# Two attentions and two normalisations on one core: the loop's tables laid out anew, and a scaling moved from VectorE to Pool

## The diff under test

The tables of the loop's three slots are laid out anew on TensorE, ScalarE and VectorE: many stages go to another head, and the projection of the next batch's B0 goes from head 14 of slot A to head 4 of slot B0 (and, at the loop's entry, out of the last starting slot; the last step keeps it, in a table named "last A"). Part 2 of first_block, the scaling of the outer output, is left out on VectorE everywhere; Pool does it, in scale_context, ahead of its addition to x. Left out below: the same removal of part 2 from the starting tables and the first slot behind the loop, and slots_of in place of SLOTS on VectorE.

```diff
@@ -98,7 +98,7 @@
-                  (11, "shift0", "B0", 0, "Y"), (13, "project", "B0", 1, "Y"), (14, "turn0", "A", 3, "X")],
+                  (11, "shift0", "B0", 0, "Y"), (14, "turn0", "A", 3, "X")],
...
-    "B0": [(2, "shift1", "B0", 0, "Y"), (3, "mix", "B", -1, "X"), (4, "route", "A", 1, "Y"), (7, "turn1", "A", 3, "X"),
-           (7, "values", "A", 4, "Y"), (11, "shift0", "B1", 0, "Y"), (15, "turn0", "B0", 0, "X")],
-    "B1": [(2, "shift1", "B1", 0, "Y"), (3, "project", "B1", 1, "Y"), (6, "turn1", "B0", 0, "X"),
-           (7, "values", "B0", 1, "Y"), (10, "norm2", "B", -1, "X"), (10, "shift0", "A", 4, "Y"),
-           (11, "context", "B0", 0, "X"), (15, "turn0", "B1", 0, "X")],
-    "A": [(2, "shift1", "A", 4, "Y"), (2, "norm_x", "A", 5, "X"), (6, "project", "A", 5, "Y"),
-          (6, "turn1", "B1", 0, "X"), (7, "values", "B1", 1, "Y"), (10, "shift0", "B0", 1, "Y"),
-          (11, "norm1", "A", 2, "Y"), (12, "context", "B1", 0, "X"), (14, "project", "B0", 2, "Y"),
-          (15, "turn0", "A", 4, "X")],
+    "B0": [(2, "shift1", "B0", 0, "Y"), (3, "mix", "B", -1, "X"), (4, "project", "B0", 1, "Y"), (6, "route", "A", 1, "Y"),
+           (7, "turn1", "A", 3, "X"), (8, "values", "A", 4, "Y"), (11, "shift0", "B1", 0, "Y"), (15, "turn0", "B0", 0, "X")],
+    "B1": [(2, "shift1", "B1", 0, "Y"), (4, "project", "B1", 1, "Y"), (6, "turn1", "B0", 0, "X"),
+           (7, "values", "B0", 1, "Y"), (9, "norm2", "B", -1, "X"), (11, "shift0", "A", 4, "Y"),
+           (12, "context", "B0", 0, "X"), (15, "turn0", "B1", 0, "X")],
+    "A": [(2, "shift1", "A", 4, "Y"), (3, "norm_x", "A", 5, "X"), (6, "project", "A", 5, "Y"),
+          (7, "turn1", "B1", 0, "X"), (8, "values", "B1", 1, "Y"), (10, "shift0", "B0", 1, "Y"), (11, "context", "B1", 0, "X"),
+          (12, "norm1", "A", 2, "Y"), (15, "turn0", "A", 4, "X")],
 }
+TENSOR_WORK["last A"] = TENSOR_WORK["A"] + [(14, "project", "B0", 2, "Y")]
...
+
+
+def slots_of(k):
+
+    return SLOTS[:2] + (("last A",) + SLOTS[2][1:],) if known(k) and k == TAIL_STEP - 1 else SLOTS
...
 
+            def scale_context(k, off):
+                b = k + off
+                pool.wait_ge(inv_std["a"], b + 1)
+                alone(pool, passed["pool"])
+                for q in range(QT):
+                    pool.tensor_scalar(t1[:, q * 128:(q + 1) * 128], context[:, q, :], st["a"][1][:, q, 0:1], st["a"][2][:, q:q + 1],
+                                       ALU.subtract, ALU.mult).then_inc(an, 1)
+
             def add_to_x(k, off):
+                scale_context(k, off)
                 b = k + off
                 pool.wait_ge(an, NA * b + 7)
                 alone(pool, passed["pool"])
...
-                              (10, save_heads, "A", 3, 0), (14, save_qk, "B0", 1, 0), (14, save_qk, "B0", 1, 1), (15, save_qk, "B0", 1, 2)],
+                              (10, save_heads, "A", 3, 0)],
...
-                "B0": [(2, save_shift, "B0", 0, 1), (3, send_shift, "B0", 0, 1), (2, save_heads, "A", 3, 1), (6, scale_inner, 2), (10, save_v, "A", 4),
-                       (11, save_shift, "B1", 0, 0), (12, send_shift, "B1", 0, 0), (10, save_heads, "B0", 0, 0), (12, route_exp, 1)],
-                "B1": [(2, save_shift, "B1", 0, 1), (3, send_shift, "B1", 0, 1), (2, save_heads, "B0", 0, 1), (5, save_qk, "B1", 1, 0),
-                       (5, save_qk, "B1", 1, 1), (6, save_qk, "B1", 1, 2), (7, save_v, "B0", 1), (11, save_norm2, -1),
-                       (11, save_shift, "A", 4, 0), (12, send_shift, "A", 4, 0), (12, save_context, "B0", 0), (10, save_heads, "B1", 0, 0)],
-                "A": [(3, save_shift, "A", 4, 1), (4, send_shift, "A", 4, 1), (3, save_norm_x, 5), (2, save_heads, "B1", 0, 1),
-                      (6, save_qk, "A", 5, 0), (6, save_qk, "A", 5, 1), (7, save_qk, "A", 5, 2), (9, save_v, "B1", 1),
-                      (10, save_shift, "B0", 1, 0), (11, send_shift, "B0", 1, 0), (12, save_norm1, 2), (10, save_heads, "A", 4, 0),
-                      (13, save_context, "B1", 0), (14, save_qk, "B0", 2, 0), (14, save_qk, "B0", 2, 1),
-                      (15, save_qk, "B0", 2, 2)],
+                "B0": [(2, save_shift, "B0", 0, 1), (2, save_heads, "A", 3, 1), (3, send_shift, "B0", 0, 1), (5, save_qk, "B0", 1, 0), (5, save_qk, "B0", 1, 1),
+                       (6, save_qk, "B0", 1, 2), (8, scale_inner, 2), (9, save_v, "A", 4), (10, save_heads, "B0", 0, 0),
+                       (11, save_shift, "B1", 0, 0), (12, send_shift, "B1", 0, 0), (12, route_exp, 1)],
+                "B1": [(2, save_shift, "B1", 0, 1), (2, save_heads, "B0", 0, 1), (3, send_shift, "B1", 0, 1), (5, save_qk, "B1", 1, 0),
+                       (5, save_qk, "B1", 1, 1), (6, save_qk, "B1", 1, 2), (8, save_v, "B0", 1), (9, save_heads, "B1", 0, 0), (10, save_norm2, -1),
+                       (11, save_shift, "A", 4, 0), (12, send_shift, "A", 4, 0), (12, save_context, "B0", 0)],
+                "A": [(2, save_shift, "A", 4, 1), (2, save_heads, "B1", 0, 1), (3, send_shift, "A", 4, 1), (4, save_norm_x, 5),
+                      (6, save_qk, "A", 5, 0), (6, save_qk, "A", 5, 1), (7, save_qk, "A", 5, 2), (8, save_v, "B1", 1),
+                      (10, save_heads, "A", 4, 0), (10, save_shift, "B0", 1, 0), (11, send_shift, "B0", 1, 0), (12, save_context, "B1", 0), (13, save_norm1, 2)],
             }
 
+            WORK["last A"] = WORK["A"] + [(14, save_qk, "B0", 2, 0), (14, save_qk, "B0", 2, 1), (15, save_qk, "B0", 2, 2)]
             def step(k):
-                for slot in SLOTS:
+                for slot in slots_of(k):
                     run_slot(k, *slot)
...
                     stats(an, base, 0, lambda q: context[:, q, :], "a")
                 elif part == 1:
                     aggregate(an, base, 2, "a")
-                elif part == 2:
-                    scale_to(an, b, "a", tile_of(t1), lambda q: context[:, q, :])
                 elif part == 3:
                     stats(an, base, 8, tile_at(xs, b), "y")
...
-                + [(h, first_block, 3, n) for n, h in enumerate((9, 11, 13))],
+                + [(h, first_block, 3, n) for n, h in ((0, 9), (1, 11))],
                 "B1": [(0, make_shift, "B1", 0, 1, 1), (2, normalise, "B0", 0, 0), (6, invert_sums, "B0", 0, 1), (7, make_shift, "A", 4, 0, 0),
                        (7, normalise, "B0", 0, 1), (7, make_shift, "A", 4, 0, 1), (15, invert_sums, "B1", 0, 0), (15, make_shift, "A", 4, 1, 0)]
                 + [(h, second_block, -1, 2 + n) for n, h in enumerate((1, 3, 6))]
                 + [(h, first_block, 3, 3 + n) for n, h in enumerate((9, 10, 14))],
-                "A": [(0, make_shift, "A", 4, 1, 1), (0, normalise, "B1", 0, 0), (7, invert_sums, "B1", 0, 1), (8, make_shift, "B0", 1, 0, 0),
+                **{name: [(0, make_shift, "A", 4, 1, 1), (0, normalise, "B1", 0, 0), (7, invert_sums, "B1", 0, 1), (8, make_shift, "B0", 1, 0, 0),
                       (7, normalise, "B1", 0, 1), (8, make_shift, "B0", 1, 0, 1), (15, invert_sums, "A", 4, 0), (15, make_shift, "B0", 1, 1, 0)]
-                + [(h, norm_x, 6, n) for n, h in enumerate((2, 4, 10))],
```

More of the change, by code:

```diff
@@ L1279, in _ @@
                 "attend A1": [(0, normalise, "A", 0, 0), (7, invert_sums, "A", 0, 1), (8, normalise, "A", 0, 1), (8, make_shift, "A", 2, 0, 0), (8, make_shift, "A", 2, 0, 1)]
-                + [(h, first_block, 0, n) for n, h in enumerate((8, 8, 9, 11, 11, 12))] + [(13, norm_x, 4, 0), (14, norm_x, 4, 1)]
+                + [(h, first_block, 0, n) for n, h in ((0, 8), (1, 8), (3, 11), (4, 11), (5, 12))] + [(13, norm_x, 4, 0), (14, norm_x, 4, 1)]
                 + [(15, make_shift, "A", 2, 1, 0), (15, make_shift, "A", 2, 1, 1), (15, invert_sums, "A", 1, 0)],
                 "attend A2": [(0, normalise, "A", 1, 0), (5, norm_x, 4, 2), (7, invert_sums, "A", 1, 1), (8, make_shift, "A", 3, 0, 0), (8, make_shift, "A", 3, 0, 1),
-                              (8, normalise, "A", 1, 1)] + [(h, first_block, 1, n) for n, h in enumerate((9, 9, 11, 12, 13, 14))]
+                              (8, normalise, "A", 1, 1)] + [(h, first_block, 1, n) for n, h in ((0, 9), (1, 9), (3, 12), (4, 13), (5, 14))]
                 + [(15, make_shift, "A", 3, 1, 0), (15, make_shift, "A", 3, 1, 1), (15, invert_sums, "A", 2, 0)],
@@ L1287, in _ @@
                 + [(h, route, 0, n) for n, h in enumerate((9, 10, 11, 13, 13, 14))]
-                + [(h, first_block, 2, n) for n, h in enumerate((9, 10, 12, 13, 14, 15))]
+                + [(h, first_block, 2, n) for n, h in ((0, 9), (1, 10), (3, 13), (4, 14), (5, 15))]
                 + [(15, make_shift, "B0", 0, 1, 0), (15, invert_sums, "A", 3, 0)],
@@ L1326, in _ @@
                 + [(h, first_block, 3, 3 + n) for n, h in enumerate((9, 10, 14))],
-                "A": [(0, make_shift, "A", 4, 1, 1), (0, normalise, "B1", 0, 0), (7, invert_sums, "B1", 0, 1), (8, make_shift, "B0", 1, 0, 0),
```

(5 more changed lines are left out.)

## The program it belongs to

```python
def _layernorm(x, axis=-1, eps=1e-05):
    m = jnp.mean(x, axis=axis, keepdims=True)
    v = jnp.var(x, axis=axis, keepdims=True)
    return (x - m) / jnp.sqrt(v + eps)

# _L0_attn_ref(x): q, k, v = x @ Wq.T, x @ Wk.T, x @ Wv.T in 16 heads of 8
attn = jax.nn.softmax(energy / jnp.sqrt(jnp.float32(D)), axis=-1)
out = jnp.einsum('bhqk,bkhd->bqhd', attn, v).reshape(B, S, D)

# _L0_ffn_ref(x): n1 = _ln(x, ln1_g, ln1_b); two attentions m on n1, mixed by mha_probs
mha_probs = jax.nn.softmax(jnp.mean(n1, axis=1) @ mha_rw + mha_rb, axis=-1)
x = x + jnp.einsum('mbtd,bm->btd', mha_out, mha_probs)
n2 = _ln(x, ln2_g, ln2_b)
# two of eight experts for each batch, chosen by the mean of n2
h = jax.nn.gelu(jnp.einsum('btd,bkdf->bktf', n2, sw1), approximate=False)
eo = jnp.einsum('bktf,bkfd->bktd', h, sw2)
return x + jnp.einsum('bktd,bk->btd', eo, topk_p)

x = L0_attn_x
x = x + _layernorm(_L0_attn_ref(_layernorm(x, axis=-1), ...), axis=-1)
x = x + _layernorm(_L0_ffn_ref(_layernorm(x, axis=-1), ...), axis=-1)
```

## The kernel as it stood

| | before |
|---|---|
| time, median of 3 runs | 898.33 us (897.93 to 900.52) |
| the profiled execution | 898.59 us, its span 896.8 us |
| busy, share of the span: TensorE | 802.6 us, 89% |
| VectorE | 719.0 us, 80% |
| ScalarE | 627.9 us, 70% |
| Pool (GpSimd) | 264.4 us, 29% |
| row maxima (VectorE), x768 | 507.0 us busy, 116.1 us of waits before them |
| exponentials (ScalarE), x768 | 441.8 us busy, 186.3 us of waits before them |
| one step of the loop, from the second reciprocal of slot A at 400.41 us to the next at 448.54 us | 48.1 us |
| in that step, from the outer aggregate (ends 421.10 us) to the next write to context (427.43 us) | 6.3 us |

### One profiled run, no edit

The page is one execution under the profiler, slowest core; times in us unless marked ns, Lnnn a source line. Parts: engine busy times, 40 slices in busy tenths (PEclk is TensorE's granted clock), DMA queues, the critical chain, the costliest instruction groups (busy, mean ns, idle before and its releaser), DMA issues.

```text
span 896.8 us, 24902 instructions
## 1 busy us (share of the span) xinstructions
PE 802.6 (89%) x7652; PEld 529.9 (59%) x7652; DVE 719.0 (80%) x1857; ACT 627.9 (70%) x1386; POOL 264.4 (29%) x420
## 2 busy tenths in 40 slices
PE   4788679999999999999999999999999999998995
PEld 2355446656565665656565656566665666655884
DVE  6777677898989898888889898988888877883776
ACT  4366556777777877777777777787777777777651
POOL 4223342333232323232333333232222322100233
PEclk9899898999999999999999999999999999999998
DMA  6621352222322222222232222322222432300011
GB/s 179 108 55 34 76 147 87 80 76 67 89 65 77 74 73 84 65 77 77 65 89 65 73 79 68 88 65 79 76 72 71 84 72 63 84 26 4 13 41 41
DMA packets 57086, 65.25 MB, mean 73 GB/s; under 512 B 6179, under 2 KB 50852, under 8 KB 52516
## 3 DMA queue, kind: packets, MB, share of 16 engines
q1 hardware_dynamic: 55300, 63.74, 26.5%
q10 hardware_dynamic: 1728, 0.79, 0.4%
HBM read 42.69 MB, written 20.97 MB: 71 GB/s over the span
## 4 chain that ended last, share of the span: by engine, by line
PE 60%; issue 8%; DVE 7%; ACT 6%; POOL 2%; DVEq 1%; DMA 1%; ACTq 1%; POOLq 0%
PE o_ps L764 18%; PE e_ps L746 16%; PE s_ps L736 12%; PE miscY L684 4%; PE miscY L690 2%; DVE u L1161 2%; ACT probs L863 2%; PE miscX L659 2%; PE miscX L724 1%; PE miscY L671 1%; DVE rowmax L1099 1%; DVE shift L1117 1%; DMA qs<-shiftrow 1%; ACT shiftrow L876 1%; PE miscX L715 1%
## 5 line engine op out<-in xcount | busy, mean ns | idle before, releaser
L1099 DVE TENSOR_REDUCE rowmax<-s_ps 128x2 f32<-128x512 f32 x768 | 507.0, 682 | 116.1 <-PE s_ps L736 106.2
L863 ACT ACTIVATE probs<-e_ps 128x512 f32<-128x512 f32 x768 | 441.8, 595 | 186.3 <-PE e_ps L746 178.6
L746 PE MATMUL e_ps<-qs,ks 128*128 128x256 bf16 x1536 | 298.4, 276 | 19.5 <-ACT probs L863 9.2
L736 PE MATMUL s_ps<-ks,qs 126*128 126x256 bf16 x1536 | 298.2, 276 | 12.6 <-DMA ks<-part_scratch 7.6
L764 PE MATMUL o_ps<-probs,vext 128*32 128x256 f32 x3072 | 208.1, 389 | 0.7 <-ACT probs L863 0.7
L746 PEld LDWEIGHTS e_ps<-qs,ks 128*128 128x128 bf16 x1536 | 120.8, 98 | 134.7 <-ACT probs L863 74.8
L736 PEld LDWEIGHTS s_ps<-ks,qs 126*128 126x128 bf16 x1536 | 149.0, 99 | 40.8 <-DVE rowmax L1099 10.8
L764 PEld LDWEIGHTS o_ps<-probs,vext 128*32 128x32 f32 x3072 | 80.6, 110 | 75.8 <-issue 35.1
L365 POOL TENSOR_TENSOR rest<-qk,parts 128x512 f32<-128x512 f32 x47 | 54.5, 1160 | 168.0 <-ACT parts L903 168.0
L373 POOL TENSOR_TENSOR parts<-rest,parts 128x512 bf16<-128x512 f32 x47 | 54.4, 1157 | 3.8
L659 PE MATMUL miscX<-ident,heads_out 128*128 128x128 f32 x192 | 36.9, 273 | 1.8 <-DVE ys L1212 0.8
(11 more groups left out here) (136 smaller groups left out, 877.5 us busy)
## 6 DMA issues: line engine op xcount, KB each, us to landing
part_scratch<-parts SPq DMA_DIRECT2D x48, 384.0 KB, 2.8
qs<-part_scratch SPq DMA_DIRECT2D x47, 192.0 KB
ks<-part_scratch SPq DMA_DIRECT2D x47, 192.0 KB
qs<-part_scratch SPq DMA_DIRECT2D x47, 128.0 KB
ks<-part_scratch SPq DMA_DIRECT2D x47, 128.0 KB
qs<-part_scratch SPq DMA_DIRECT2D x49, 64.0 KB
ks<-part_scratch SPq DMA_DIRECT2D x49, 64.0 KB
out<-result SPq DMA_DIRECT2D x16, 128.0 KB, 1.8
```

The source lines that it names most:

```text
L736: last = pe.matmul(s_ps[(r + h) % 3][:, q * T:(q + 1) * T], qs[r][0:SHIFT, h, q * 128:(q + 1) * 128], ks[r][0:SHIFT, h, :], start=True, st ...
L746: last = pe.matmul(e_ps[h % 2][:, q * T:(q + 1) * T], ks[r][:, h, q * 128:(q + 1) * 128], qs[r][:, h, :], start=True, stop=True)
L863: act.activation(probs[:, h, :], e_ps[h % 2][:, :], ACT.Exp).then_inc(e_done, 1)
L1099: dve.tensor_reduce(rowmax[:, h // HALF, :, h % HALF:h % HALF + 1], s_ps[(ring3(kind, k, off) + h) % 3][:, :].rearrange("p (q n) -> p q n" ...
```

## Measured

Faster: a run takes 2.7% less time than it did.

The changed kernel takes 875.37 us (median of 4 runs, 873.64 to 876.26) against 899.0 us before in the same comparison: a ratio of 0.9734 with a 95% interval of 0.9711 to 0.9756, 23.6 us less.

What follows compares the result with a forecast made beforehand. TensorE was taken to set the loop's pace, losing time largely to waits at two shared PSUM banks. 898.3 - 13 (tables) - 1 (scaling on Pool) gave about 885 us, between 872 and 899.

Steps and rivals of the forecast that it cites:

- What bounds the loop: Loop: TensorE sets the pace, busy 66.4 of 70 us, losing largely to waits at shared PSUM banks X and Y.
- Half of the waits would come back: Loop, banks X and Y: about half of 26.7 us returns, some 13 us; the rest becomes row-maxima and exponential waits.
- the list of five: TensorE's five waits at banks X and Y, 200 to 760 us: 9.4, 4.9, 4.5, 4.3 and 3.6, together 26.7 us.
- Which waits count: The new tables move the waiting neighbours apart, first norm2 to head 9 and context to 12 (10 and 11 before).
- The even load of the slots: Slots A and B0: a projection and three ScalarE copies leave crowded A for B0, which has none; no chance given.
- The scaling gives back 1 us: Scaling moved from VectorE to Pool, 0.4 to 0.7 us each, off the path: gives back 1 us or so.
- The strongest way to the other side: Slot B0 overfull, ScalarE and VectorE behind, Pool slowing VectorE: 0.7 us a step, 907 us; chance of slower 0.13.

## Review

### Why the prediction was right in its direction, too small for the tables and wrong in sign for the scaling

**The main cause.** The gain is the tables' alone. With the scaling left on VectorE and only the new tables of TensorE and ScalarE, the kernel took 872.2 us against 899.6 (ratio 0.9689); a step of the loop fell from 48.12 to 45.58 us. (VectorE's own tables lose the scaling and are otherwise unchanged.) TensorE works through its table in order, and before the change it stood at certain entries until another engine had finished what they need: emptied a shared PSUM bank, copied an operand, or made the row shifts. Set apart by a head, such a wait finds its work done. Setting entries back in the changed kernel, a step of 45.57 us lengthened by 0.85 us with the next B0's projection back at the end of slot A, by 0.67 with two pairs at bank Y close again (the values' copy and the shift behind it in slot B0, the shift and the projection in slot B1), by 0.44 with the values right behind slot A's projection, and by 0.54 with norm2, context and the shift of slot B1 close again. These sum to 2.50 us beside the 2.55 of the whole, but they do not match place by place: 0.67 us against 0.93 between slots B0 and B1, 1.83 against 1.62 in the rest of the step. Other moved entries were not set back alone, so the list is not shown to be complete.

**What bounds the loop: right.** TensorE was busy for 66.4 of 70 us and VectorE for 61.8; the forecast took TensorE's waits at the two shared banks as the thing to be won. Five of them, 26.7 us between 200 and 760 us, came down to 2.1 us between 200 and 740. Their sum was not a price, though: three of the five are waits of weight loads, which run beside the multiplications, and only 14.3 of the 26.7 us are idle time of the multiplications. Over nine equal steps that idle time fell from 25.6 to 11.8 us while the steps became 23.0 us shorter.

**Half of the waits would come back: the step that failed, by its size.** The forecast was 13 us for the tables, since the rest should turn into waits for the row maxima and the exponentials. The tables alone gave 27.5 us (899.6 to 872.2), twice as much, and with the scaling moved too nine steps of the loop gave back 9 x 2.55 = 23.0 us. Some of the waits did turn: weight loads for the scores waited 14.7 us for row maxima where it was 3.8. Those for the exponentials did not grow: TensorE's own were 5.0 us and became 4.3. (Its weight loads' fell from 56.3 to 43.8, but idle time without a releaser ahead of the same loads rose from 18.8 to 32.5.) And the list of five left out what the projection at the end of slot A was losing, by its copies on ScalarE ahead of the exponentials: moved alone in the kernel before, with route and values after it, it shortened a step by 0.98 us, and TensorE's waits for the exponentials fell from 4.4 to 0.5 us between 200 and 740 us.

**Luck in the total.** The time came within 9.6 us of the forecast partly because its two terms missed in opposite directions: the tables gave 14 us more than forecast, and the scaling alone cost 3.7 us where it was to give 1. With the tables alone the time, 872.2 us, would have been at the very end of the range, 872.

**Which waits count: wrong in the largest of them.** The forecast named norm2 and context first, with 9.4 us of waits. Set close again in the changed kernel, without anything else, they cost nothing (874.9 us, a step of 45.56), and neither did the shift between them moved back a head by itself (874.6). Only both together cost 0.54 us a step. The wait for the copy of norm2 came only where the wait for the shift stood a head ahead of it. The row that ends the wait was read rightly, but its total was not a price that can be had by moving that one entry.

**The even load of the slots: a rival that doesn't hold as such.** The projection of the next batch's B0 went from the fullest slot, A, to B0, the one without a projection. With it put back at the end of slot A, only the stretch that holds both of its places lengthened; the stretch from slot B0 to slot B1, and that from B1 to A, stayed at 13.47 and 16.49 us. That stretch does the same work either way, so it was the place among its neighbours that cost: set back, the projection waited for the copy of norm1 that it reads (7.1 us of its weight loads' time, 2.3 in the changed kernel), and TensorE waited longer for the exponentials (8.5 us, 4.3). How the loss divides between the two was not tried.

**The scaling gives back 1 us: wrong in its sign.** The scaling on Pool alone made the kernel slower, 903.4 us, ratio 1.0047 (1.0027 to 1.0066). In the loop it is indeed off the path: a step is 48.13 us with it and 48.12 without. The forecast left out the starting slots ahead of the loop. There VectorE's table has the statistics of x three heads behind the aggregate, where the loop has fourteen, and VectorE now waits for two scalings and an addition on Pool: 8.2 us in three waits, 0.6 with the scaling on VectorE; from the first attention to the fourth it took 65.7 us where it was 62.2. The estimate of 0.4 to 0.7 us for one scaling was also low: it takes 0.80. The Trainium skill (GPSIMD Engine Reference, "3.1 Elementwise — side-by-side cycle accounting") keeps to VectorE for elementwise work, with an addition 1.96 times slower on GpSimd; the trace agrees in the direction, with 804 against 343 ns for this scaling, 2.3 times.

**The strongest way to the other side** was a slot B0 that falls behind with projection, copies, route and mix together, and VectorE's instructions slowed by Pool, 0.7 us a step longer. It did not come: the stretch from slot A to slot B0 became 0.92 us shorter and the one behind it 0.93, and the route, whose gap to the values shrank from three heads to two, is not in the list of waits any more. Some slowing shows, without a price: with the scaling alone on Pool, the first instruction of VectorE's row shifts took 234 ns in the mean where it took 190 (70 of them, 3.1 us in all), and the step kept its length.

### What to carry to other kernels

Where an engine runs in order through a table, read its waits from the timeline, one after the other, before adding them up: a wait can be the shadow of the one before it, so that either of the two moves is enough and the second is worth nothing (here 0, 0, and 0.54 us a step for both). Moving entries by a head, away from the copy they wait for, can be worth more than taking work off an engine: 0.67 us a step for two such pairs, against nothing for 0.6 us of VectorE's time. And when work goes to a slower, idler engine, look at the prologue as well as at the loop, since there the consumer may come directly behind it.

### What the runs showed of the hardware

VectorE's lateness at the shift of slot B1 coincides with Pool's work. In the changed kernel's timeline, two scalings of 128 x 128 and a tiny shift instruction stand beside Pool's splitting of q and k into parts:

```profile
419.79 1.44 DVE L1176 TENSOR_SCALAR u<-ys,mvz,rsz 128x128 f32 x2
419.99 1.16 POOL L370 TENSOR_TENSOR rest<-qk,parts 128x512 f32<-128x512 f32 x1 [1.64 <-ACT parts L917]
...
422.04 1.16 POOL L378 TENSOR_TENSOR parts<-rest,parts 128x512 bf16<-128x512 f32 x1
422.26 0.97 DVE L1132 SCALAR_TENSOR_TENSOR shift<-rowmax,shift 128x16 bf16<-128x16 f32 x1
```

The same shift instruction takes 0.17 us elsewhere in the step (at 414.39 us), and here ends 0.03 us after Pool's instruction, at 423.23 against 423.20; the two scalings take 1.44 us, where the outer output's two, of the same size, took 0.60 on VectorE in the kernel before (at 422.49 us). The Trainium skill (SBUF — State Buffer, "SBUF: two separate sides") states that VectorE and GpSimd share a pair of ports under an exclusive lock, which the instruction that starts first holds to its end; on VectorE's side it names instructions in a two-port mode, and, against a GpSimd instruction that reads SBUF, those with two inputs in SBUF. For the shift instruction, which has two such inputs, the trace agrees, by these ends. That lock was not tried by a run of its own here.
